# Attention of 16 heads: rows made in place as float32, and second-half queries against a summed state of the first-half keys

## The diff under test

Queries and keys are projected group by group with weights padded to 32 rows a head (a row for the 1, 16 features, 15 zeros), and one operation of ScalarE (q) or VectorE (k) copies them from PSUM to SBUF as float32, adding the row of ones; the trip through DRAM and the split in two parts are gone. Scores are float32 products of 32 rows, four heads side by side. Queries of the second half no longer meet the four key tiles of the first half one by one. With a = (1, q/4) and c = (1, k), (a·c)² is the sum over pairs i, j of a_i a_j c_i c_j, and it is written with squares of (a_i + a_j) and of a_i: 136 pairs and 17 own terms, 153 features. GpSimd makes the features of the keys, TensorE sums feature times value over the 512 tokens into a state (128 rows and 25 over, `sum_states`), the constant products `sums_of_two` and `sums_over` make the sums of the queries, ScalarE squares them, and two products with the state add them to the sums (`add_far`). What is left within the halves is cut into five quads of 512 columns for four heads. `x_T` gets a buffer of its own, and all squares are ScalarE's. The diff, cut to its core; what it removes of the former `score`, `add_step`, `group` and `norm_group` stands in the code above:

```diff
--- before.py
+++ after.py
...
-TILE_ORDER = (0, 7, 1, 6, 2, 5, 3, 4)
 RING = 4
+TERMS = 1 + FEAT
+SHIFTS = FEAT // 2
+TERMS_AGAIN = TERMS + SHIFTS
+PAIRS = SHIFTS * TERMS
+FEATURES = PAIRS + TERMS
+OVER = FEATURES - P
...
+        row_ones, sums_of_two, sums_over = sb("row_ones", [P, 1]), sb("sums_of_two", [P, P]), sb("sums_over", [P, HPG * OVER])
+        own_head = sb("own_head", [HPG * OVER, HPG, 2 * HD])
+        FAR_TILES = NT // HALVES
+        row_tiles = [slice(STRIP * h, STRIP * (h + 1)) for h in range(HPG)]
+        q_rows, k_rows = ([sb(f"{n}_rows{k}", [P, T]) for k in range(2)] for n in "qk")
+        probs = [sb(f"probs{n}", [P, HPG, BANK]) for n in range(RING)]
+        over = sb("over", [HPG * OVER, BANK])
         v_strips = sb("v_strips", [P, NT, HEADS, STRIP])
+        k_tok = [sb(f"k_tok{k}", [P, GROUPS, FAR_TILES * HPG, TERMS_AGAIN]) for k in range(2)]
+        k_half = [sb(f"k_half{k}", [P, GROUPS, FAR_TILES * HPG]) for k in range(2)]
+        own_factor = sb("own_factor", [P, FAR_TILES * HPG, TERMS])
+        features, features_over = ([sb(f"{n}{k}", [P, FAR_TILES * HPG, size]) for k in range(2)] for n, size in (("features", P), ("features_over", OVER)))
+        state, state_over = ([sb(f"{n}{k}", [rows, HPG, STRIP]) for k in range(2)] for n, rows in (("state", P), ("state_over", HPG * OVER)))
...
+        FAR = 2
+        QUADS = (((0, 0, 512),), ((1, 128, 256), (3, 384, 128), (1, 384, 128)), (), ((4, 512, 512),), ((2, 256, 256), (6, 768, 256)),
+                 ((5, 640, 256), (7, 896, 128), (5, 896, 128)))
+        DIAGONALS = (1, 2, 0, 1, 2, 2)
...
-            def parts_to_dram(n):
-                sp.wait_ge(split, n + 1)
-                for part, buf in enumerate((hi, lo)):
-                    sp.dma_start(parts[n, part], buf[n % STAGES][:, :].bitcast(F32)).then_inc(parts_out[n % STAGES], LOADED)
...
-                PAIR = HPG // 2 * FEAT
-                for k, (stacked, twice, once) in enumerate(((q_rows, (0, 1), 2), (k_rows, (1, 2), 0))):
-                    n = N_PARTS * b + 2 * (gi // 2) + k
-                    sp.wait_ge(parts_out[n % STAGES], 2 * LOADED * (n // STAGES + 1))
-                    for pair in range(2):
-                        here = slice(HPG * FEAT * (gi % 2) + PAIR * pair, HPG * FEAT * (gi % 2) + PAIR * (pair + 1))
-                        low, high = (parts[n, part, here].rearrange("(h f) t -> f h t", f=FEAT) for part in (1, 0))
-                        rows_of = lambda blk, count=1: slice(pair * TILE_ROWS + 1 + FEAT * blk, pair * TILE_ROWS + 1 + FEAT * (blk + count))
-                        for blk in twice:
-                            sp.dma_start(stacked[gi % 2][rows_of(blk), :, :].bitcast(F32), high).then_inc(rows_in[gi % 2], LOADED)
-                        sp.dma_start(stacked[gi % 2][rows_of(once), :, :].bitcast(F32), low).then_inc(rows_in[gi % 2], LOADED)
...
+            def project_q(n):
+                b, gi = divmod(n, GROUPS)
+                slot_free(pe, "q", n)
+                out = slot_of("q", n)
+                if gi == 0:
+                    pe.wait_ge(x_in[b], LOADED)
                 for a in halves:
-                    mm = nc.tensor.matmul(out[:, a], (wk if k else wq)[:, unit * P:(unit + 1) * P],
-                                          x_T[:, b * T + a.start:b * T + a.stop], start=True, stop=True)
-                mm.then_inc(projected, 1)
-            pe.wait_ge(w_in, 2 * LOADED)
-            for use, (kind, n) in enumerate(PROJECTIONS):
-                out = tiles[use % len(tiles)]
-                if use >= len(tiles):
-                    tile_read(pe, use - len(tiles))
-                if kind == "parts":
-                    if n == 0:
-                        pe.wait_ge(x_in[0], LOADED)
-                    project(out, n)
-                    continue
-                elif kind == "values":
-                    if n == 0:
-                        pe.wait_ge(v_in, 4 * LOADED)
-                    else:
-                        pe.wait_ge(x_in[n], LOADED)
-                    for t in range(NT):
-                        mm = nc.tensor.matmul(out[:, t * P:(t + 1) * P], x_T[:, n * T + t * P:n * T + (t + 1) * P], wv[:, :],
-                                              start=True, stop=True)
-                else:
-                    pe.wait_ge(x_scanned, 2 * NB)
-                    for gi in range(GROUPS):
-                        mm = nc.tensor.matmul(out[:, gi * NB * NT:(gi + 1) * NB * NT], wv_strips[:, gi, :], x_before[:, :],
-                                              start=True, stop=True)
-                mm.then_inc(projected, 1)
-            for use in range(len(PROJECTIONS) - len(tiles), len(PROJECTIONS)):
-                tile_read(pe, use)
-            def score(g, m):
-                i, a, heads = BLOCKS[m]
-                gi, keys = g % GROUPS, slice(tile(i) * P, (tile(i) + 1) * P)
-                queries = slice(from_of(i, a), (a + 1) * BANK)
-                slot = slot_of("block", N_BLOCKS * g + m)
-                slot_free(pe, "block", N_BLOCKS * g + m)
-                if m == 0:
-                    pe.wait_ge(rows_in[gi % 2], ROW_DMAS * LOADED * (g // 2 + 1))
-                for one_of, h in enumerate((0, 1) if heads == ALL else (heads.start,)):
-                    for n, rows in enumerate(row_tiles):
-                        to = n * BANK + one_of * (BANK // 2)
-                        mm = nc.tensor.matmul(slot[:, to:to + queries.stop - queries.start], k_rows[gi % 2][rows, h, keys],
-                                              q_rows[gi % 2][rows, h, queries], start=True, stop=True)
+                    mm = nc.tensor.matmul(out[:, a], wq_rows[:, gi, :], x_T[:, b * T + a.start:b * T + a.stop], start=True, stop=True)
+                mm.then_inc(rows_projected, 1)
...
+            def score(g, q):
+                for pair in range(HPG // 2):
+                    slot_free(pe, "quad", (g, q, pair))
+                if q == 0:
+                    pe.wait_ge(q_done, g + 1)
+                    pe.wait_ge(k_done, g + 1)
+                to = 0
+                for tile, start, width in QUADS[q]:
+                    for h in range(HPG):
+                        pair, bank = divmod(h, 2)
+                        out = slot_of("quad", (g, q, pair))
+                        mm = nc.tensor.matmul(out[:, bank * BANK + to:bank * BANK + to + width], k_rows[g % 2][row_tiles[h], tile * P:(tile + 1) * P],
+                                              q_rows[g % 2][row_tiles[h], start:start + width], start=True, stop=True)
+                    to += width
                 mm.then_inc(scores_ready, 1)
-            def project_next(g):
-                for which in jobs_of(g, "parts"):
-                    slot_free(pe, "parts", which)
-                    project(slot_of("parts", which), which)
+            def score_far(g):
+                for pair in range(HPG // 2):
+                    slot_free(pe, "quad", (g, FAR, pair))
+                for h in range(HPG):
+                    pair, bank = divmod(h, 2)
+                    mm = nc.tensor.matmul(slot_of("quad", (g, FAR, pair))[:, halves[bank]], sums_of_two[row_tiles[h], :],
+                                          q_rows[g % 2][row_tiles[h], halves[1]], start=True, stop=True)
+                mm.then_inc(scores_ready, 1)
+            def score_over(g):
+                slot_free(pe, "over", g)
+                nc.tensor.matmul(slot_of("over", g)[0:HPG * OVER, halves[0]], sums_over[:, :], q_rows[g % 2][:, halves[1]],
+                                 start=True, stop=True).then_inc(scores_ready, 1)
+            def sum_states(g):
+                gi = g % GROUPS
+                slot_free(pe, "state", g)
+                out = slot_of("state", g)
+                pe.wait_ge(features_done, 2 * g + 2)
+                pe.wait_ge(strips_done, g + 1)
+                D = 2 * HD
+                for t in range(FAR_TILES):
+                    for h in range(HPG):
+                        nc.tensor.matmul(out[:, h * D:(h + 1) * D], features[g % 2][:, t * HPG + h, :], v_strips[:, t, HPG * gi + h, 0:D],
+                                         start=(t == 0 and h == 0), stop=False)
+                    mm = nc.tensor.matmul(out[0:HPG * OVER, HPG * D:2 * HPG * D], features_over[g % 2][:, t * HPG:(t + 1) * HPG, :].rearrange("p h f -> p (h f)"),
+                                          v_strips[:, t, HPG * gi:HPG * (gi + 1), 0:D], start=False, stop=(t == FAR_TILES - 1))
+                mm.then_inc(state_ready, 1)
+            def add_values(g, q):
+                gi = g % GROUPS
+                if q == 0:
+                    pe.wait_ge(strips_done, g + 1)
+                    if g >= 1:
+                        pe.wait_ge(sums_read[0], g)
+                pe.wait_ge(masked, masks_to(g, q))
+                to = 0
+                for tile, start, width in QUADS[q]:
+                    for h in range(HPG):
```

(231 more changed lines are left out.)

453 lines of the change are left out of this document (99 added, 354 removed).

## The program it belongs to

```python
# hidden_states (4, 1024, 128); 16 heads, 16 features for q and k, 8 values
def taylor_feature_map(x):
    x2 = x[..., :, None] * x[..., None, :]
    off = x2[..., IU, JU]
    diag = jnp.square(x)
    ones = jnp.ones_like(x[..., :1])
    return jnp.concatenate([ones, x / RRD, diag / (RD * R2), off / RD], axis=-1)
q = taylor_feature_map((hidden_states @ Wq.T) by head)
k = taylor_feature_map((hidden_states @ Wk.T) by head)
v = (hidden_states @ Wv.T) by head
kv = jnp.cumsum(k[..., None, :] * v[..., :, None], axis=2)
y = jnp.einsum('bhtD,bhtdD->bhtd', q, kv)
denom = jnp.sum(q * jnp.cumsum(k, axis=2), axis=-1, keepdims=True) + EPS
return (y / denom) @ Wo.T
```

## Where the time went without the edit

| | before |
|---|---|
| median of 3 runs (lowest, highest) | 574.73 us (570.39, 576.33) |
| the profiled execution's span, slowest core | 572.3 us |
| spans of the 8 cores | 562.3 to 572.3 us |
| mean granted TensorE clock of the cores | 0.950 to 0.961 |
| TensorE busy (share, instructions) | 504.9 us (88%, 3500) |
| ScalarE busy | 444.5 us (78%, 756) |
| VectorE busy | 408.4 us (71%, 982) |
| GpSimd busy | 178.0 us (31%, 223) |
| DMA: bytes, share of 16 engines by the queue of transfers | 56.76 MB, 49.7% |

### Profiler output for the unedited kernel

The page is one execution under the profiler, slowest core; times in us unless marked ns, Lnnn a source line. Parts: engine busy times, 40 slices in busy tenths (PEclk is TensorE's granted clock), DMA queues, the critical chain, the costliest instruction groups (busy, mean ns, idle before and its releaser), DMA issues. The chain is left out here.

```text
span 572.3 us, 10567 instructions; the slowest of 8 cores (562.3 to 572.3 us)
## 1 busy us (share of the span) xinstructions
PE 504.9 (88%) x3500; PEld 275.1 (48%) x3500; DVE 408.4 (71%) x982; ACT 444.5 (78%) x756; POOL 178.0 (31%) x223
## 2 busy tenths in 40 slices
PE   4854999999999999999999998994899999995775
PEld 1621333333344333343334344453688788884554
DVE  2512466457878488875887759648799999987676
ACT  1443899999988999989998953953599899984564
POOL 9000122002221022210222101105676676756334
PEclk9957999999999999999999998997699999997898
DMA  7999888888988879888795137000000000000000
GB/s 193 228 138 223 206 176 173 174 130 166 177 167 154 141 170 200 174 114 178 106 146 72 19 69 241 2 1 0 0 2 2 2 1 2 1 2 1 0 2 18
DMA packets 22264, 56.76 MB, mean 99 GB/s; under 512 B 6209, under 2 KB 8642, under 8 KB 21954
## 3 DMA queue, kind: packets, MB, share of 16 engines
q1 hardware_dynamic: 22178, 56.03, 49.7%
q10 hardware_dynamic: 32, 0.07, 0.1%
HBM read 34.84 MB, written 17.04 MB: 91 GB/s over the span
## 5 line engine op out<-in xcount | busy, mean ns | idle before, releaser
L576 ACT ACTIVATE att_probs<-att_slot 128x1024 f32<-128x1024 f32 (+2 forms) x296 | 255.8, 986 | 20.4 <-PE att_slot L435 19.0
L473 PE MATMUL att_sums<-att_probs,att_v_strips 128*32 128x512 f32 (+3 forms) x1536 | 153.5, 498 | 0.0
L435 PE MATMUL att_slot<-att_q_rows,att_k_rows 49*128 49x512 f32 (+3 forms) x768 | 120.1, 400 | 17.4 <-DMA att_k_rows<-parts 7.6
L738 DVE SCALAR_TENSOR_TENSOR att_probs<-att_probs,att_causal 128x256 f32<-128x256 f32 x192 | 100.2, 559 | 31.5 <-ACT att_probs L576 31.2
L435 PEld LDWEIGHTS att_slot<-att_q_rows,att_k_rows 49*128 49x128 f32 x768 | 60.1, 189 | 129.9 <-ACT att_probs L576 82.1
L841 POOL TENSOR_TENSOR att_probs<-att_probs 128x1024 f32<-128x1024 f32 (+1 forms) x24 | 44.2, 1841 | 228.2 <-DVE att_probs L732 228.2
L473 PEld LDWEIGHTS att_sums<-att_probs,att_v_strips 128*32 128x32 f32 x1536 | 34.7, 109 | 49.7 <-issue 31.8
L646 DVE SCALAR_TENSOR_TENSOR att_lo<-att_slot,att_hi 128x1024 fp32r<-128x1024 f32 x16 | 19.6, 1224 | 36.8 <-ACT att_hi L561 36.8
L732 DVE COPY att_probs<-att_slot 128x1024 f32<-128x1024 f32 (+1 forms) x24 | 22.9, 955 | 23.5 <-PE att_slot L435 23.5
L561 ACT ACTIVATE att_hi<-att_slot 128x1024 fp32r<-128x1024 f32 x16 | 16.4, 1025 | 28.9 <-PE att_slot L391 17.3
L707 DVE TENSOR_TENSOR y_strips<-att_sums,att_before 128x512 f32<-128x512 f32 x32 | 21.9, 688 | 13.6 <-PE att_sums L473 13.6
(11 more groups left out here) (253 smaller groups left out, 864.4 us busy)
## 6 DMA issues: line engine op xcount, KB each, us to landing
att_q_rows<-parts SPq DMA_DIRECT2D x96, 128.0 KB, 4.4
att_k_rows<-parts SPq DMA_DIRECT2D x96, 128.0 KB, 7.0
parts<-att_hi SPq DMA_DIRECT2D x16, 512.0 KB, 4.2
parts<-att_lo SPq DMA_DIRECT2D x16, 512.0 KB, 6.0
den<-in_xT SPq DMA_DIRECT2D x4, 512.0 KB, 8.2
rec_x_in_tok<-in_x SPq DMA_DIRECT2D x4, 512.0 KB, 6.6
num<-y_strips SPq DMA_DIRECT2D x63, 32.0 KB
den<-y_strips SPq DMA_DIRECT2D x63, 32.0 KB
```

Source lines behind the costliest of these rows:

```text
L435: mm = nc.tensor.matmul(slot[:, to:to + queries.stop - queries.start], k_rows[gi % 2][rows, h, keys], q_rows[gi % 2][rows, h, queries], st ...
L473: mm = nc.tensor.matmul(sums[STRIP * h:STRIP * h + STRIP, from_:to], v_strips[:, j, HPG * gi + h, :], probs[i % RING][:, h, from_ - lo_:to ...
L576: nc.scalar.activation(probs_of(m), scores_of(g, m), ACT.Square).then_inc(squared, 1)
L738: nc.vector.scalar_tensor_tensor(diag, diag, 1.0, causal[:, None, :].to_broadcast([P, n_heads_of(m), P]), ALU.add, ALU.mult).then_inc(prob ...
```

## A guess before measuring

TensorE was taken to bound the attention groups, ScalarE close behind. 4.5 us more in each of 16 groups (plus 72), less an earlier start of 15 to 20, gave net plus 54, shortened slightly for overlap: 622 us, range 588 to 662.

## Measured

Change in run time: +25.3%.

The kernel with the change took 720.83 us (median of five runs, 717.49 to 728.54) where the one before took 575.62 in the same runs: 1.253 times as long, interval 1.247 to 1.260. In the profiled run all eight cores were slower than before, with spans of 705.5 to 718.7 us, so this is no effect of one core.

The account below looks back on a forecast made before the run.

Parts of the forecast that it names:

- TensorE bounds, and ScalarE isn't what ends last any more: Attention groups: TensorE sets the time, about 22.5 us a group after; ScalarE falls from 16.5 to about 14.3.
- The start 15 to 20 us earlier: Before attention: rows no longer go out to DRAM and back, so first scores start some 15 to 20 us earlier.
- The unit prices: TensorE products in attention: float32 score quad 1.05 us, value step 1.00, two far value products 1.9, float32 projection 1.91.
- The sum for an ordinary group: TensorE's product prices in one attention group, together about 22.5 us with 0.9 for token and value projections spread over the batch.
- Its bounds: State sum on TensorE: 40 passes with wide weights, some 0.08 to 0.11 us each, 3.2 to 4.4 a group.
- The upper bound for a load of wide weights: State sum on TensorE: some 0.11 us a pass, 4.4 us for the 40 passes.
- Shortened a little, because overheads overlap: Whole kernel: net plus 54 us shortened a little because part of the float32 overheads overlap, giving about 622 us.
- The strongest way to the other side: Attention: ScalarE's squares set TensorE's spacing before; a group takes 17 us, kernel about 545; chance 0.12 faster by over 1%.

## Review

### Why the prediction missed by 99 us, and what the change costs

The forecast was 622 us, slower by 46; it came out at 721, slower by 145. The direction and the engine were right, the sum was far too low. Two kinds of products are named below: the state sum, 40 passes a group of feature times value, and the overflow scores behind it, one float32 product of 512 columns for those 25 features of each of the four heads that don't fit into 128.

- **The main cause of the outcome.** TensorE was the busiest engine before (89.65 of the 90 us from 150 to 240, ScalarE 84.32), and the change gives it more to do in each of the 16 attention groups while it takes work from ScalarE, which was not the bound in the new kernel: an ordinary group took 27.6 us on TensorE after the change (its overflow scores start at 131.74 us and the next group's at 159.37), against about 18 before. With the state undone (second-half queries meet the four first-half key tiles directly again) and the float32 rows kept the kernel took 676.2 us, in one run, and with those rows' score products in the short format as well 625.5, against 575.6 before. Undone in this order, the far state is worth 45 us, the float32 score product 51, and what is left of the rows, twice as many projections of 1,024 columns and an order of work in which TensorE waits, 50, after a start that is 17 us earlier. Of the state's 45 us, 26 are the clock. At full clock its own products are no cheaper than what they replace: state sum 4.55 us, far scores 1.07, overflow scores 0.95 and far values 1.74 are 8.3 us a group, and four quads of scores and values are four times 2.07, 8.3 too.
- **"TensorE bounds, and ScalarE isn't what ends last any more": right.** ScalarE's busy time fell from 444.5 to 387.2 us and nothing came of it; between 60 and 480 us it waited 121.8 us for scores.
- **The start 15 to 20 us earlier: right.** The first score starts at 17.1 us instead of 34.2.
- **The unit prices: right where one product follows another.** Quads of scores were put at 1.05 us and take 1.07, values at 1.00 and take 1.00, the two far value products at 1.9 and take 1.74. For the kernel before, these prices give 5.9 us for a group's 4,608 columns of scores, 9.0 for the values and 16.9 with the projection, where 6.4, 9.5 and 17.8 were put to meet the spacing of 18: an amount that the prices of long products don't hold was in that kernel too, and the sum for the new one had none.
- **The sum left out the waits between engines: the first missed term.** The sum for an ordinary group was 21.6 us (22.5 less 0.9 for the projections of the next batch). In a kernel whose state sum moves 128 columns a pass, and keeps the clock full by that, it takes 24.45 us (99.28 to 123.72, from one group's overflow scores to the next's), 2.85 more. Of these, 1.65 are waits in every group: 0.99 for VectorE's mask, and 0.19, 0.23 and 0.24 for slots that ScalarE had to clear, two of them behind the projections, which so cost 4.4 us and not 3.8. Over 16 groups the waits are 26 us.
- **The state sum was priced too low: the second.** Its bounds were 3.2 to 4.4 us, and the total of 22.5 holds some 3.55 for it; at full clock it takes 4.55 us (119.17 to 123.72 in the same kernel), ten passes in 1.11. The upper bound for a load of wide weights was the right price. This is 16 us, and the other products together make 3.
- **The clock was taken as full: the third.** The state sum's head products of 16 columns keep TensorE busy without a gap, and inside them, in most groups, the granted clock fell to half, 1.2 of 2.4 GHz; the overflow scores behind took 1.97 us instead of 1.02. With 128 columns in each pass, and nothing of TensorE's work less, the kernel took 694.8 us, 26 less.
- **The groups with the next batch's projections: the fourth.** The projections themselves were put at 3.6 us a batch and take 3.8 (1.88 for the values, 1.92 for the keys by token). But in the kernel that keeps the clock in its state sums such a group took 32.9 us (148.17 to 181.03), 8.4 more than an ordinary one: VectorE copied and summed the next keys (3.3 us) ahead of the mask that TensorE needed, TensorE waited 3.44 us for it, some 2.3 more than the waits of an ordinary group there (0.19 and 0.99), and the clock fell in that pause (the value products behind it took 1.94 us instead of 1.07), which is the rest. Three groups are like this, 14 us beyond the 3.6 each; the first of them, with VectorE's scans in it too, adds some 7. With the mask put first the wait was gone, and the kernel took 713.5 us, 7 less.
- **"Shortened a little, because overheads overlap": wrong.** The sum was 629 and I took 7 us off; no run shows such an overlap.

26, 16, 3, 26, 14, 7 and 7 are 99 us, what was missed. The strongest way to the other side, that ScalarE's squares had set TensorE's spacing before and a group would take 17 us, is refuted for the new kernel: with the clock kept full, TensorE's own products filled 22.8 us of an ordinary group's 24.45.

Of the 50 us that remain between the kernel before and the one with direct quads and short-format scores, the parts are argued, not measured one by one. A second projection a group is 2 us of TensorE, 31 in all, but with half of all tokens left out of the q and k projections, in the kernel with direct quads and float32 rows, only 11.5 of 27 us came back (664.6 us against 676.2), since the q projection's time was made up by a wait for ScalarE. That kernel's order of work was written for the experiment, and another order might wait less. Likewise the 51 us of the float32 score product are less than its price on TensorE: four heads by 512 columns are 0.64 us dearer, nine quads in 16 groups 92 us, and TensorE's waits took back the rest. Whether the state would pay if its passes were both wide and fewer, or with rows in the short format, wasn't tried.

Why float32 scores cost so much: four heads by 512 columns are eight instructions and 1.07 us in float32, four instructions and 0.43 us in the short format. The Trainium skill (FP8 and Floating Point Precision, TensorE Precision Notes) counts four passes through the array for true float32. The trace agrees as far as it shows them: a float32 product is two instructions, and with 256 of 512 columns left out of each of a projection's four instructions it took 0.85 us less, 0.21 us for 256 columns, which is two cycles of 2.4 GHz a column in each instruction and four in the product. The whole price of a quad is 2.5 times the short format's and not four times. The kernel before had both parts of each value in the 49 rows of one short-format product, and paid 0.66 us for four products of 512 columns, two side by side.

### What to carry to other kernels

Packing the extra precision into unused rows of the array was cheap on TensorE (0.66 us for four heads by 512 columns), and float32 products in its place were dear (1.07); relief for ScalarE and the transfers is worth nothing when TensorE, which sets the time, pays for it. A sum over tokens with narrow moving operands costs its weight loads, with 16 columns moved as with 128, and its price is passes times about 0.11 us at full clock with 128 columns of weights. Set the whole of what a summed state adds beside what it takes away, on the engine that sets the time: here both were 8.3 us a group. Add to a sum of prices what every hand-off of an in-order queue costs, group by group: here it was 1.65 us in 24.45.

### What the runs showed of the hardware

A TensorE that the profile shows as busy all the time can still lose its clock: in the state sum, passes of 16 moved columns ran back to back, the granted clock was 0.60 from 128.4 to 137.0 us, and with the same number of passes of 128 moved columns it stayed at 1.00 and the kernel was 26 us faster. An ordinary group of the kernel after the change took 27.6 us where the clock fell and 24.25 where it didn't (on core 0, from 129.18 to 153.43 us). The Trainium skill (TensorE: Matmul & The Clock Gate) says that the gate follows how busy the array has lately been; the trace bears that out only in part: by the profile's share the engine was busy throughout both state sums, and the clock fell in the one whose passes moved 16 columns. It doesn't happen each time: in three of the 16 groups on the profiled core, and in five on cores 0, 6 and 7, the overflow scores ran at full clock (1.05 us, on the profiled core at 274.75, 332.35 and 465.64), and what differed there is open.
